# Attention on TensorE: probabilities transposed as 64-row halves in units of 1024 keys, instead of full 128-row blocks in groups of 512

**Profile.** One profiled execution on the slowest core, in us unless ns is written; L12 is line 12 of the kernel. 1 busy time (PEld: TensorE's weight loads), 2 busy tenths in 40 slices (PEclk: granted clock), 3 DMA queues, 4 the chain that ended last, 5 costly groups with the idle time before them and its releaser, 6 DMA issues. The chain is left out here.

```text
span 8326.8 us, 150231 instructions
## 1 busy us (share of the span) xinstructions
PE 7047.6 (85%) x47940; PEld 4977.0 (60%) x47940; DVE 6032.8 (72%) x8278; ACT 4649.6 (56%) x7795; POOL 5789.0 (70%) x4008
## 2 busy tenths in 40 slices
PE   8799999999999984788878888888888885766993
PEld 6677777777777762455555555555555554545882
DVE  4477777767777764899989899989999897640116
ACT  2376767667677653666666666666656663211223
POOL 0177777777777762999889898898989896322005
PEclk9899999999999986888888898888988897988996
DMA  3301011010010014111122111221112211332213
GB/s 103 101 0 26 0 26 26 0 26 12 13 26 0 6 56 157 69 65 61 60 68 71 65 55 66 68 72 64 54 66 68 72 62 53 139 129 95 68 56 125
DMA packets 175723, 489.44 MB, mean 59 GB/s; under 512 B 31894, under 2 KB 70452, under 8 KB 154160
## 3 DMA queue, kind: packets, MB, share of 16 engines
q1 hardware_dynamic: 158256, 442.45, 16.4%
q10 hardware_dynamic: 10880, 25.28, 0.8%
q0 software_dynamic: 6144, 16.33, 0.6%
HBM read 360.72 MB, written 123.73 MB: 58 GB/s over the span
## 5 line engine op out<-in xcount | busy, mean ns | idle before, releaser
L1439 POOL TENSOR_TENSOR hh<-dtx,bb 128x1024 f32<-128x1024 f32 x1024 | 2403.9, 2368 | 337.5 <-PE mb_ps_y L1147 332.6
L1516 DVE TENSOR_TENSOR_SCAN hh<-mb_ps_da,state,hh 128x512 f32<-128x512 f32 x2048 | 2490.8, 1266 | 162.1 <-ACT mb_ps_da L1308 96.2
L638 POOL TENSOR_TENSOR p_lo<-p_turned 128x512 bf16<-128x512 f32 x2048 | 2064.8, 1039 | 590.8 <-ACT p_turned L602 573.8
L1308 ACT ACTIVATE mb_ps_da<-dt,amat 128x512 f32<-128x512 f32 x2048 | 1393.9, 686 | 1168.0 <-DVE hh L1516 1160.2
L656 DVE TENSOR_SCALAR_CACHE_REDUCE prob<-ps_s 128x1024 f32<-128x1024 f32 x1024 | 1213.2, 1222 | 395.7 <-PE ps_s L537 395.7
L1147 PEld LDWEIGHTS mb_ps_y<-ident,hh 128*128 128x128 f32 x8192 | 1043.8, 153 | 617.3 <-issue 376.8
L1147 PE MATMUL mb_ps_y<-ident,hh 128*128 128x128 f32 x8192 | 1180.2, 294 | 185.6 <-ACT dt L1322 110.1
L545 PE MATMUL ps_t<-ident,prob 128*128 128x128 f32 x8192 | 1310.1, 283 | 3.5 <-issue 2.7
L602 ACT ACTIVATE p_turned<-ps_t 128x512 f32<-128x512 f32 x1280 | 762.7, 596 | 810.9 <-PE ps_t L545 810.9
L596 ACT ACTIVATE prob<-prob,nmx 128x1024 f32<-128x1024 f32 x1024 | 1165.8, 1141 | 30.7 <-DVE nmx L661 29.4
L545 PEld LDWEIGHTS ps_t<-ident,prob 128*128 128x128 f32 x8192 | 861.6, 141 | 390.9 <-issue 377.7
(11 more groups left out here) (226 smaller groups left out, 8259.4 us busy)
## 6 DMA issues: line engine op xcount, KB each, us to landing
bb<-mb_bc SPq DMA_DIRECT2D x128, 1024.0 KB, 4.7
cc<-mb_bc SPq DMA_DIRECT2D x256, 256.0 KB, 3.1
q_head<-q_full SPq DMA_DIRECT2D x16, 1024.0 KB, 17.0
mb_u<-u SPq DMA_DIRECT2D x32, 512.0 KB, 3.3
m_dirs<-dtx SPq DMA_DIRECT2D x32, 512.0 KB, 8.3
ex_w<-in_L_ffn_w SPq DMA_DIRECT2D x16, 1024.0 KB, 7.5
xbuf<-ml_zero SPq DMA_DIRECT2D x16, 640.0 KB, 5.5
ex_xr<-xbuf SPq DMA_DIRECT2D x40, 256.0 KB, 2.7
```

The source lines that it names most:

```text
L638: pool.tensor_tensor(lo[:, k % RING, :], pt[:, k % RING, :], hi_view[:, k % RING, 1::2], ALU.subtract).then_inc(lo_ready, 1)
L1308: act.activation(ps_da[:, exp_bank(e), :], dt[:, j, blk, :], ACT.Exp, scale=amat[:, j, blk, r % S:r % S + 1]).then_inc(da_ready, 1)
L1439: pool.tensor_tensor(hh[:, r % RING], dtx[:, j, half(r // S)], bb[:, r % S, :].unsqueeze(1).broadcast_to([P, HK, CH]), ALU.mult).then_inc( ...
L1516: dve.tensor_tensor_scan(h, a, h, state[:, s.j, q % S, blk:blk + 1], ALU.mult, ALU.add).then_inc(scanned, 1)
```

**Timings so far.**

- median of 3 runs: 8325.03 us (8324.12 to 8332.88)
- the profiled execution, time: 8328.63 us
- its span: 8326.8 us
- PE busy in the span: 7047.6 us (85%)
- DVE, ACT, POOL busy: 6032.8, 4649.6, 5789.0 us
- mean granted TensorE clock: 0.906
- L545 transposes: x8192, mean 283 ns
- L537 scores: x4096, mean 618 ns
- L557, L558 values: x8192 each, mean 220 and 193 ns
- L602 ACT and L666 DVE copies: x1280 mean 596 ns, x768 mean 692 ns
- L638 POOL low parts: x2048, mean 1039 ns
- L656 DVE, L596 ACT: x1024 each, mean 1222 and 1141 ns

**Computes.**

```
scores = einsum('bgnc,bgmc->bgnm', qf, kf) * (1.0 / sqrt(c))     # b=2, g=4, n=m=4096; c=256, of which 64 a head
attn = softmax(scores, axis=-1)
ctx = einsum('bgnm,bgmc->bgnc', attn, vf)
```

**Patch.**

- A unit is 1024 keys, four units a tile (`UNITS`, `KB` = 8 blocks of 128 keys). Both banks of `ps_t` belong to one unit: bank `half` takes the queries of that row half.
- Each block of 128 keys is turned by two transposes of 64 queries, one on each row half, against the 64x64 corner of the identity; 16 a unit, 64 a tile.
- The copy `i` moves bank `i % 2` of unit `i // 2` to the columns of that half in `p_turned`. ACT takes 0, 2, 4, 5, 6, DVE 1, 3, 7.
- Every unit begins with one part of scores. Between its two halves stands the wait for the exponentials of the unit and for both copies of the unit before (`may_turn`). Transposes follow, then the values of two units before (`LAG` = 2).
- POOL makes the low parts in two halves of four blocks, each with its own signal; values wait for each half.
- ACT and DVE issue their work in the order of units; the next-but-one query tile is copied after unit 0.

```diff
-    RING = 4
-    pt = sb("p_turned", [P, RING, CH])
-    lo = sb("p_lo", [P, RING, CH], BF16)
+    UNITS = 4
+    KB = QT // UNITS
+    pt = sb("p_turned", [P, UNITS, KB, P])
+    lo = sb("p_lo", [P, UNITS, KB, P], BF16)
...
-    TG = L // CH
-    LAG = 3
+    LAG = 2
     scale = 1.0 / 16.0
-    ON_ACT, ON_DVE = (2, 3, 5, 6, 7), (0, 1, 4)
+    ON_ACT, ON_DVE = (0, 2, 4, 5, 6), (1, 3, 7)
     HALF = PAIR // 2
-    SECOND_AT, FIRST_AT, Q_AT = 1, 5, 1
-
-    hi_view = pt[:, :, :].bitcast(BF16)
+    Q_AT = 0
+
+    hi_view = pt[:, :, :, :].bitcast(BF16)
...
     def turned(eng, g, k):
         if k < 0:
-            g, k = g - 1, k + TG
-        if k in ON_ACT:
-            eng.wait_ge(pt_act, ONE + g * len(ON_ACT) + ON_ACT.index(k) + 1)
-        else:
-            eng.wait_ge(pt_dve, ONE + g * len(ON_DVE) + ON_DVE.index(k) + 1)
+            g, k = g - 1, k + UNITS
+        acts, dves = (len([i for i in on if i < 2 * k + 2]) for on in (ON_ACT, ON_DVE))
+        eng.wait_ge(pt_act, ONE + g * len(ON_ACT) + acts)
+        eng.wait_ge(pt_dve, ONE + g * len(ON_DVE) + dves)
+
+    def half_rows(half):
+        return slice(DH * half, DH * half + DH)
+
+    def turned_half(i):
+
+        return pt[:, i // 2, :, half_rows(i % 2)], ps_t[:, i % 2, :].rearrange("p (m q) -> p m q", q=DH)
...
-            def scores(g, u, j, p):
+            def scores(g, u, j, p, s=None, k=0):
                 pe.wait_ge(s_copied, ONE + g * PAIR + p + 1)
                 for half in range(2):
                     rows = slice(DH * half, DH * half + DH)
+                    if half and s is not None:
+                        may_turn(s, k)
                     last = pe.matmul(ps_s[:, p % 2, half, :], qcur[u][rows, :], kf[j][rows, p, :], start=True, stop=True)
                 last.then_inc(s_ready, 1)
+            def may_turn(s, k):
+
+                pe.wait_ge(exp_ready, ONE + s.g * PAIR + k + 1)
+                turned(pe, s.g, k - 1)
+
             def transposes(s, k):
-                pe.wait_ge(exp_ready, ONE + s.g * PAIR + k // 2 + 1)
-                turned(pe, s.g, k - 2)
-                for m in range(4):
-                    last = pe.transpose(ps_t[:, k % 2, m * P:(m + 1) * P],
-                                        prob[s.u][:, (4 * k + m) * P:(4 * k + m + 1) * P], ident[:, :])
+                for m in range(KB):
+                    for half in range(2):
+                        rows = half_rows(half)
+                        last = pe.transpose(ps_t[:, half, m * DH:(m + 1) * DH],
+                                            prob[s.u][rows, (KB * k + m) * P:(KB * k + m + 1) * P], ident[rows, rows])
                 last.then_inc(t_ready, 1)
             def values(g, u, j, k):
-                pe.wait_ge(lo_ready, ONE + g * TG + k + 1)
                 if k == 0:
                     pe.wait_ge(o_ready, ONE + g + 1)
-                for m in range(4):
-                    his = hi_view[:, k % RING, 2 * m * P + 1:2 * (m + 1) * P:2]
-                    los = lo[:, k % RING, m * P:(m + 1) * P]
-                    pe.matmul(ps_o[:, u, 0:P], his, vv[j][:, 4 * k + m, :], start=(k == 0 and m == 0), stop=False)
-                    last = pe.matmul(ps_o[:, u, 0:DH], los, vv[j][:, 4 * k + m, 0:DH], start=False, stop=(k == TG - 1 and m == 3))
+                for m in range(KB):
+                    if m % (KB // 2) == 0:
+                        pe.wait_ge(lo_ready, ONE + (g * UNITS + k) * 2 + m // (KB // 2) + 1)
+                    his = hi_view[:, k, m, 1::2]
+                    pe.matmul(ps_o[:, u, 0:P], his, vv[j][:, KB * k + m, :], start=(k == 0 and m == 0), stop=False)
+                    last = pe.matmul(ps_o[:, u, 0:DH], lo[:, k, m, :], vv[j][:, KB * k + m, 0:DH], start=False,
+                                     stop=(k == UNITS - 1 and m == KB - 1))
                 last.then_inc(pv_done, 1)
             def step(s):
-                for k in range(TG):
+                for k in range(UNITS):
+                    if k < HALF and s.after:
+                        scores(s.g + 1, 1 - s.u, s.ja, HALF + k, s, k)
+                    elif k < HALF or not s.q_after:
+                        may_turn(s, k)
+                    else:
+                        if k == HALF:
+                            pe.wait_ge(q_ready, ONE + s.g + 3)
+                            if s.q_next_head:
+                                pe.wait_ge(loaded[s.j2], ONE + (s.hpa + 1) * 16 * LOADS)
+                        scores(s.g + 2, s.u, s.j2, k - HALF, s, k)
                     transposes(s, k)
                     if k >= LAG:
                         values(s.g, s.u, s.j, k - LAG)
                     elif s.before:
-                        values(s.g - 1, 1 - s.u, s.jb, TG - LAG + k)
-                    if s.after and k == SECOND_AT:
-                        for p in range(HALF, PAIR):
-                            scores(s.g + 1, 1 - s.u, s.ja, p)
-                    if s.q_after and k == FIRST_AT:
-                        pe.wait_ge(q_ready, ONE + s.g + 3)
-                        if s.q_next_head:
-                            pe.wait_ge(loaded[s.j2], ONE + (s.hpa + 1) * 16 * LOADS)
-                        for p in range(HALF):
-                            scores(s.g + 2, s.u, s.j2, p)
+                        values(s.g - 1, 1 - s.u, s.jb, UNITS - LAG + k)
                 if not s.after:
                     for k in range(LAG):
-                        values(s.g, s.u, s.j, TG - LAG + k)
+                        values(s.g, s.u, s.j, UNITS - LAG + k)
...
-            def turn(s, k):
-                act.wait_ge(t_ready, ONE + s.g * TG + k + 1)
-                act.wait_ge(pv_done, ONE + s.g * TG + k + 1)
-                act.activation(pt[:, k % RING, :], ps_t[:, k % 2, :], ACT.Copy).then_inc(pt_act, 1)
+            def turn(s, i):
+                act.wait_ge(t_ready, ONE + s.g * UNITS + i // 2 + 1)
+                act.wait_ge(pv_done, ONE + s.g * UNITS + i // 2 + 1)
+                to, of = turned_half(i)
+                act.activation(to, of, ACT.Copy).then_inc(pt_act, 1)
             def step(s):
-                exps(s.g, s.u, 3)
-                turn(s, 2)
-                turn(s, 3)
-                if s.after:
-                    exps(s.g + 1, 1 - s.u, 0)
-                turn(s, 5)
-                if s.after:
-                    exps(s.g + 1, 1 - s.u, 1)
-                turn(s, 6)
-                turn(s, 7)
-                if s.after:
-                    exps(s.g + 1, 1 - s.u, 2)
+                for k in range(UNITS):
+                    for i in (2 * k, 2 * k + 1):
+                        if i in ON_ACT:
+                            turn(s, i)
+                    if k < HALF:
+                        exps(s.g, s.u, HALF + k)
+                    elif s.after:
+                        exps(s.g + 1, 1 - s.u, k - HALF)
             act.preload_act_table(ACT.Exp)
-            for c in range(3):
+            for c in range(HALF):
...
-            def lows(s, k):
-                turned(pool, s.g, k)
-                pool.tensor_tensor(lo[:, k % RING, :], pt[:, k % RING, :], hi_view[:, k % RING, 1::2], ALU.subtract).then_inc(lo_ready, 1)
+            def lows(s, k, part):
+                if part == 0:
+                    turned(pool, s.g, k)
+                ms = slice(part * KB // 2, (part + 1) * KB // 2)
+                pool.tensor_tensor(lo[:, k, ms, :], pt[:, k, ms, :], hi_view[:, k, ms, 1::2], ALU.subtract).then_inc(lo_ready, 1)
             def step(s):
-                for k in range(TG):
-                    lows(s, k)
+                for k in range(UNITS):
+                    for part in range(2):
+                        lows(s, k, part)
                     if k == Q_AT and s.q_after:
...
-            def turn(s, k):
-                dve.wait_ge(t_ready, ONE + s.g * TG + k + 1)
-                dve.wait_ge(pv_done, ONE + s.g * TG + k + 1)
-                dve.tensor_copy(pt[:, k % RING, :], ps_t[:, k % 2, :]).then_inc(pt_dve, 1)
+            def turn(s, i):
+                dve.wait_ge(t_ready, ONE + s.g * UNITS + i // 2 + 1)
+                dve.wait_ge(pv_done, ONE + s.g * UNITS + i // 2 + 1)
+                to, of = turned_half(i)
+                dve.tensor_copy(to, of).then_inc(pt_dve, 1)
...
-                dve.wait_ge(pv_done, ONE + (g + 1) * TG + 4)
+                dve.wait_ge(pv_done, ONE + (g + 1) * UNITS + UNITS)
...
-                turn(s, 0)
-                turn(s, 1)
-                if s.before:
-                    total(s.g - 1, 1 - s.u)
-                if s.after:
-                    for p in range(HALF, PAIR):
-                        copies(s.g + 1, 1 - s.u, p)
-                    maximum(s.g + 1, 1 - s.u)
-                turn(s, 4)
-                if s.before:
-                    if s.oh_again:
-                        dve.wait_ge(o_stored, ONE + (s.h - 1) * 16)
-                    finish(s.g - 1, s.tb, 1 - s.u, s.jb)
-                if s.q_after:
```

(21 more changed lines are left out.)

**Predicted.** TensorE was taken to set attention's pace at 10.55 us a step; with the copy wait's loop, 7.23 + 2.87 = 10.1, so 256 x (10.55 - 10.1) = 115 us saved, about 8210 against the median, range 8030 to 8350.

**Outcome.** The kernel now needs 1.0% less time.

The changed kernel takes 8243.77 us in the median of 4 runs (8233.1 to 8247.64), the kernel before beside it 8324.58 us: ratio 0.990, 95% interval [0.9882, 0.9917]. It is faster by 81 us; 115 were forecast. That the total fell so near is partly luck: attention gave only 44 us, and another 48 came from a stage whose code is unchanged, which the prediction had put at nothing.

The account below looks back on a forecast made before the run.

Parts of the forecast that it names:

- Half transposes at 0.50 for 16, both halves at once: PE in attention: 16 alternating half transposes take 0.50 us, replacing eight full ones at 0.87; -0.37 us a unit.
- Rival 1: PE's weight loads of the two row halves take turns; 11.7 to 12.1 us a step, about 8660, slower; chance 0.12.
- The loop through the wait: Attention, transposes to next transposes through copy, second score half: 2.41 us a unit, 2.82 plus 0.02 to 0.07 in unit 2.
- PE's own path, 2.35: Attention: TensorE's work alone, without the new wait, takes 2.35 us a unit, 9.40 a step, 1.15 less than before.
- Rival 3: The new wait costs nothing, leaving PE's own 9.40 us a step: -294 us, 8031; chance 0.10.
- DVE, ACT and POOL not late: Attention: next copies start on time; DVE has 1.92 us a unit, POOL's 8.30 a step is below 10.1.
- Ring and q tile: each freed a unit or more ahead: Attention: ring and q tile come free a unit or more early; no time added for them.
- the forecast of 10.1: Attention step: 7.23 for three units of 2.41 plus 2.87 for unit 2 makes 10.1 us, against 10.55 before.
- Rival 4: The loop is 0.05 to 0.13 us longer a unit: 10.3 to 10.6 a step, 8260 to 8340; chance 0.16.
- everything behind it, 5251 us, is not touched: Stages behind attention, 5251 us of the 8326.8 us span, are not touched by the change.
- Passes in order of issue (rival 2): Score passes go strictly in issue order, half 1 0.43 us after half 0: 11.1 a step, +145 us, 8470; chance 0.05.

Follow-up runs that it names:

- full_rows: Changed kernel with full transposes again (128 queries x 128 keys, four into each bank), all else as changed: 8675.90 us, ratio 1.042 to the kernel before.
- wait_last: Changed kernel with the waits on exponentials and copies moved from between the score halves to behind both: 8046.40 us, ratio 0.9668 to the kernel before.
- last_q_first: Changed kernel with the wait behind both score halves and the q tile copied at the start of the step: 8011.93 us, ratio 0.963 to the kernel before.
- q_first: Changed kernel with POOL copying the q tile at the start of the step, ahead of unit 0's low parts: 8155.61 us, 0.9803 of the kernel before.
- after_again: The changed kernel run once more, nothing altered: 8246.39 us, ratio 0.9907 to the kernel before; scan 3773.1 us.
- before_again: The kernel before run once more with a profile, nothing altered: 8325.40 us, ratio 1.0003; scan 3810.6 us.
- pad_two: Kernel before with idle instructions ahead of the attention loop, 229 on ScalarE and 236 on VectorE, and four more semaphores: 8283.84 us, ratio 0.9953.
- half_by_half: Changed kernel with a unit's eight transposes of the first row half issued before the eight of the second: 8330.05 us, ratio 1.001 to the kernel before.
- both: Changed kernel with the q tile copied at the step's start and copy 4 moved from ACT to DVE: 8136.98 us, 0.9771 of the kernel before.

**Why the prediction was right, and where it wasn't.**

- **Half transposes at 0.50 for 16, both halves at once**: right, and `full_rows` prices them: 0.53 us a unit, where the rows had 0.37 for the feeding and 0.15 for going from halves to full rows, which then lies within the loop too. Rival 1 is out.
- **The loop through the wait**: right. 2.41 forecast, 2.40 measured; 2.87 with ACT's pair, 2.79 measured. `wait_last` takes the second half's feed out of the loop, and the loop is gone.
- **PE's own path, 2.35**: right, 2.34 in four units of `last_q_first`. Rival 3's 9.40 a step was within reach, by an edit of a few lines.
- **DVE, ACT and POOL not late**: right for the copies and the low parts. DVE, ACT and POOL are busy for 7.65, 7.38 and 8.35 us of the step against 7.69, 7.40 and 8.30.
- **"Ring and q tile: each freed a unit or more ahead"**: this is the step that failed. I asked when the q tile comes free, not when its copy on POOL is done. It stands behind two low parts of 2.04 us together, which start when the copies of `p_turned` are done (2000.77); in units of 2.4 us the copy then ends at 2003.04, when PE has already fed the last values ahead of the scores that need it (2002.98). Price: 0.33 us in one unit of four. `q_first` returns 80 us to the stage, and its step of 10.00 shows the rest of the sum to have been 0.1 too high rather than too low: with the q tile in time the forecast of 10.1 holds to 0.1. Of the 0.37 by which the second half's load is late, 0.26 isn't the wait itself but the register operations queued behind it (2003.18 + 0.07, as in an ordinary unit, would be 2003.25; it came at 2003.51). The trace after the change shows this apart: in 13 of the written-out tiles, whose waits need no such arithmetic, the q tile's copy ends as late, 0.04 ahead of DVE's copy (692.144 and 692.189 in one of them), and yet the q unit takes 2.46 us there, the same as their ordinary units, against 2.74 in the loops. The late tile cost time because it kept the sequencer from running ahead. Rival 4 named "three semaphores one behind another" and had this size, 10.3 to 10.6, with a chance of 0.16. It was the case that came about in attention, where 10.3 was the upper end of the forecast.
- **"everything behind it, 5251 us, is not touched"**: it isn't, in code, and yet the scan got 48 us faster. The prediction put this term at nothing; `after_again` and `before_again` repeat it, and `pad_two` brings it about with idle instructions alone. Without that the same kernel would have taken about 8292 us, inside the range but 82 above the forecast. The gain forecast for attention was 115 us and 44 came. Of the 71 missing, 61 are the step (10.34 for 10.10: 0.33 for the q tile less 0.09 elsewhere), and 10 come because the stage's length over 256 is further above the median step than before (10.44 and 10.34; before 10.61 and 10.55).
- **Passes in order of issue (rival 2)**: not so. The Trainium skill (TensorE: Matmul & The Clock Gate, Part 3) has matmuls start strictly in program order. In the ordinary unit the second half's first pass starts at 2000.742, 0.07 behind the first half's and ahead of its second pass at 2001.209. Whole matmuls of the code would still be in order there; the transposes are not: in `half_by_half` the first of half 1 starts with three of half 0's still to start. That kernel also shows where the rule has its truth: half 1 doesn't run ahead freely, and issued half by half attention takes 50 us longer than before the change, 2765.9 for 2715.8.

**What to carry to other kernels.**

When a wait moves into the middle of a stream, work out the loop that it closes (feed, tail, copy, semaphore, load, feed) and compare it with the engine's own path; here it was 2.40 in the ordinary units and 2.79 in the pair unit against 2.34, and putting the wait behind the work that doesn't need it was worth 188 us in attention. Every wait of the bottleneck engine has its own producer: look at the end of each small copy, not only at its engine's busy share. And when an edit moves the time by a per cent, compare the untouched stages too: 48 of this gain's 87 us were there.

**What the runs showed of the hardware.**

- The scan took 3763 to 3783 us in the profiles of all nine kernels in the new form and of the two with ScalarE and VectorE padded, and 3811 to 3817 us in the two of the kernel before and with TensorE alone padded. The granted clock was 0.89 in the first set (0.88 in `both`, the slowest of it) and 0.87 in the second, and PE, with all matmuls on record, was busy 2989 us (`pad_two`) and 3062 us (before) for the same 13312.
- Register operations of PE's sequencer start about 0.1 us apart, hidden or not: behind the late wait at 2003.208, .331, .423, and the load behind them at .507; while it ran ahead in the ordinary unit at 1999.910, 2000.053 and 2000.146.
- A weight load that waits for a semaphore itself started 0.05 us behind the end of the copy that releases it (2006.25 to 2006.30); behind a sequencer operation that waits, 0.12 behind (`both`, and the written-out tiles of `q_first`).
- Two row halves transpose at once, two 64x64 fp32 transposes every 0.062 us, if they are issued in turns and both halves are free. Issued half by half, half 1 started only after the fifth of half 0.
